# Head mixing without rotation: products from PSUM, shares normalised before weighting, the sum over heads on TensorE

**Profile.** The page is one execution under the profiler, slowest core; times in us unless marked ns, Lnnn a source line. Parts: engine busy times, 40 slices in busy tenths (PEclk is TensorE's granted clock), DMA queues, the critical chain, the costliest instruction groups (busy, mean ns, idle before and its releaser), DMA issues. The chain is left out here.

```text
span 2473.8 us, 39683 instructions
## 1 busy us (share of the span) xinstructions
PE 1779.9 (72%) x10236; PEld 979.0 (40%) x10236; DVE 1473.9 (60%) x2831; ACT 975.3 (39%) x2201; POOL 860.2 (35%) x860
## 2 busy tenths in 40 slices
PE   3391489989998998999349089997545454559998
PEld 3281145545554554555338034443212221224443
DVE  4021256656665665666402156664999999956666
ACT  1150146556664665656025044443111111124444
POOL 2404513323332332323230510111867777721110
PEclk9996579999999998999569589998555555569999
DMA  5123642442424334243512300001000000010000
GB/s 164 53 68 83 148 87 54 92 89 45 79 54 80 68 77 79 54 79 66 139 53 66 104 20 17 8 17 51 0 26 13 13 13 13 8 45 17 17 17 13
DMA packets 169333, 135.40 MB, mean 55 GB/s; under 512 B 15281, under 2 KB 162156, under 8 KB 167116
## 3 DMA queue, kind: packets, MB, share of 16 engines
q1 hardware_dynamic: 165080, 125.01, 22.0%
q0 software_dynamic: 4096, 8.40, 1.2%
HBM read 75.13 MB, written 57.41 MB: 54 GB/s over the span
## 5 line engine op out<-in xcount | busy, mean ns | idle before, releaser
L1540 DVE TENSOR_REDUCE s_row_max<-s_s_psum 128x1 f32<-128x384 f32 (+3 forms) x735 | 453.3, 639 | 223.0 <-PE s_s_psum L1345 212.3
L1469 ACT ACTIVATE s_prob<-s_sT_psum 128x512 f32<-128x512 f32 (+3 forms) x1040 | 398.4, 444 | 231.1 <-PE s_sT_psum L1359 223.2
L1343 PE MATMUL s_s_psum<-s_ks,s_qs 96*128 96x128 bf16 (+3 forms) x1070 | 293.5, 307 | 32.1 <-DMA s_ks<-s_stack 13.5
L1357 PE MATMUL s_sT_psum<-s_qs,s_ks 99*128 99x512 bf16 (+3 forms) x1040 | 293.0, 305 | 32.4 <-issue 25.2
L1359 PE MATMUL s_sT_psum<-causal_k,ident 128*128 128x128 bf16 x1040 | 221.3, 221 | 0.0
L1345 PE MATMUL s_s_psum<-causal_q,ident 128*128 128x128 bf16 x1070 | 212.3, 224 | 0.0
L194 POOL TENSOR_TENSOR s_var_eps<-s_mean_var,eps 128x4 f32<-128x4 f32 x37 | 7.4, 200 | 577.3 <-DVE s_mean_var L187 577.3
L1745 POOL TENSOR_TENSOR s_weighted<-s_prob,s_raw 128x2048 f32<-128x2048 f32 x33 | 180.3, 5465 | 66.8 <-ACT s_prob L1811 66.8
L1371 PE MATMUL s_pv_psum<-s_prob,s_va 128*32 128x512 f32 (+3 forms) x2072 | 197.0, 446 | 0.0
L1343 PEld LDWEIGHTS s_s_psum<-s_ks,s_qs 96*128 96x128 bf16 x1070 | 104.8, 99 | 193.7 <-issue 162.3
L743 PE MATMUL s_u_psum<-s_xT,s_w_up 128*128 128x512 f32 x328 | 170.6, 602 | 3.2 <-DVE s_gated L919 3.2
(11 more groups left out here) (201 smaller groups left out, 3374.1 us busy)
## 6 DMA issues: line engine op xcount, KB each, us to landing
s_stack<-s_parts SPq DMA_DIRECT2D x80, 192.0 KB, 2.8
s_qs<-s_stack SPq DMA_DIRECT2D x40, 384.0 KB, 9.5
s_ks<-s_stack SPq DMA_DIRECT2D x40, 384.0 KB, 10.9
s_stack<-s_parts SPq DMA_DIRECT2D x80, 128.0 KB, 2.8
s_x_in<-x_after SPq DMA_DIRECT2D x38, 256.0 KB, 2.9
s_w<-in_L_ffn_w SPq DMA_DIRECT2D x32, 256.0 KB
x_after<-s_x_out SPq DMA_DIRECT2D x24, 256.0 KB, 3.1
s_xs<-sorted_x SPq DMA_DIRECT2D x46, 128.0 KB, 2.1
```

What stands on the lines that cost most here:

```text
L1343: last = mm(out, qs[0:ROWS, par, c, pair, hp, qt * P:(qt + 1) * P], ks[0:ROWS, par, c, pair, 0:W], start=True, stop=True)
L1357: last = mm(out, ks[0:ROWS + 3, par, c, pair, kt * P:(kt + 1) * P], qs[0:ROWS + 3, par, c, pair, hp, q0:T], start=True, stop=True)
L1469: nc.scalar.activation(prob[:, (4 * kt + i) % 8, q0:T], sT_psum[:, i, q0:T], ACT.Exp, scale=SCALE)\
L1540: nc.vector.tensor_reduce(row_max[:, g % 2, 4 * qt + heads[0]:4 * qt + heads[-1] + 1], scores, AX.X, ALU.max)\
```

**Starting point.**

| what | value |
|---|---|
| time, median of 3 runs (range) | 2477.66 us (2474.03 to 2478.52) |
| span of the profiled execution | 2473.8 us (it has no time of its own beside this span) |
| head mixing, from the store that ends the stage before to the first load of the stage after | 1708.1 to 2178.3 us |
| one token tile inside a batch, from the start of L1785 to its next start (1886.25 to 1898.79) | 12.54 us |
| 1850 to 1900 us: busy PE, DVE, ACT, POOL | 22.30, 48.63, 6.78, 38.82 of 50.00 us |
| 1850 to 1900 us: granted TensorE clock | 0.50 |

**Reference program.**

```python
q = (x @ Wq + bq).reshape(B, T, 16, 8)
kv = ((x @ Wdown + bdown) @ Wup + bup).reshape(B, T, 16, 16)
k, v = jnp.split(kv, 2, axis=-1)
q = apply_rope(q)          # turns pairs of features by an angle that depends on the token t alone
k = apply_rope(k)          # the same angle for the k of the same token
att = softmax(jnp.einsum('bthd,btgd->bthg', q, k) / jnp.sqrt(8.), axis=-1)
out = jnp.einsum('bthg,btgd->bthd', att, v).reshape(B, T, 128)
return out @ Wout + bout   # x = x + this, where the x that goes in above is layernorm(x)
```

**Modification.** The rotation goes, with its table and the swapped halves of q, k and their biases. q is no longer copied: VectorE multiplies it out of PSUM with k in SBUF. The exponentials are divided by their sum before they weight v, and the shares are stored with g outermost. GpSimd's product is laid out g, h, d. The sum over g becomes 16 matmuls against the identity that accumulate in PSUM, which also transposes the result. All loops over batches are written out, and the order of the work on each engine changes.

```diff
-    QW, KW = 2 * W, 3 * W
+    KW = 2 * W
 # GpSimd
-                    tt(turned[:, k], raw[:, j, 0:4 * W], rope[:, j, :], ALU.mult).then_inc(turned_ready, 1)
-                    tt(rotated[:, k].rearrange("p (x w) -> p x w", x=2), halves[:, :, 0, :], halves[:, :, 1, :], ALU.add)
-                    p_ = prob[:, k].rearrange("p (h o g) -> p h o g", h=H, o=1).broadcast_to([P, H, DH, H])
+                    pool.wait_ge(share_ready, n + 1)
+                    if n >= 2:
+                        pool.wait_ge(headsT_in_psum, n - 1)
+                    p_ = share[:, k].rearrange("p (g h o) -> p g h o", g=H, o=1).broadcast_to([P, H, H, DH])
+                    v_ = kv[:, j, W:2 * W].rearrange("p (g o d) -> p g o d", o=1, d=DH).broadcast_to([P, H, H, DH])
+                    nc.gpsimd.tensor_tensor(weighted[:, k].rearrange("p (g h d) -> p g h d", g=H, d=DH), p_, v_, ALU.mult)
 # TensorE
+                def project(n):
+                    if n >= 2:
+                        pe.wait_ge(score_step, 3 * (n - 2) + 1)
+                        pe.wait_ge(kv_ready, n - 1)
+                    mm(q_psum[:, k, 0:W], xT[:, par, own], w_q[:, :], start=True, stop=False)
+                    mm(q_psum[:, k, 0:W], ones_row[:, :], b_q[:, :], start=False, stop=True)
+                    mm(kv_psum[:, k, 0:KW], latent[:, par, own], w_kv[:, :], start=True, stop=True).then_inc(projected, 1)
-                    nc.tensor.transpose(headsT_psum[:, 0:P], heads_out[:, k, :], ident[:, :]).then_inc(headsT_in_psum, 1)
+                def mix(n):
+                    pe.wait_ge(weighted_ready, n + 1)
+                    for g in range(H):
+                        last = mm(headsT_psum[:, 0:P], weighted[:, k, g * W:(g + 1) * W], ident[:, :],
+                                  start=(g == 0), stop=(g == H - 1))
+                    last.then_inc(headsT_in_psum, 1)
+                for n in range(NT):
+                    if j == 1 and b + 1 < NB:
+                        turn_x(b + 1)
+                    if n + 2 < NT:
+                        project(n + 2)
+                    if j == 1 and b + 1 < NB:
+                        compress(b + 1)
+                    if n > 0:
+                        finish(n - 1)
+                    mix(n)
+                finish(NT - 1)
 # ScalarE
-                    nc.scalar.activation(raw[:, j, 0:QW], q_psum[:, k, 0:QW], ACT.Copy)
-                    nc.scalar.activation(raw[:, j, QW:QW + KW], kv_psum[:, k, 0:KW], ACT.Copy).then_inc(raw_ready, 1)
+                    nc.scalar.activation(kv[:, n % J, :], kv_psum[:, n % 2, 0:KW], ACT.Copy).then_inc(kv_ready, 1)
+                for n in range(NT):
+                    ...
+                    if n + 2 < NT:
+                        store_kv(n + 2)
+                    ...
+                    if n + 1 < NT:
+                        exps(n + 1)
+                    store_heads(n)
 # VectorE, in compare
-                    q = rotated[:, k, 0:W].rearrange("p (h o d) -> p h o d", h=H, o=1).broadcast_to([P, H, H, DH])
-                    key = rotated[:, k, W:2 * W].rearrange("p (o g d) -> p o g d", o=1, d=DH).broadcast_to([P, H, H, DH])
+                    q = q_psum[:, k, 0:W].rearrange("p (h o d) -> p h o d", h=H, o=1).broadcast_to([P, H, H, DH])
+                    key = kv[:, n % J, 0:W].rearrange("p (o g d) -> p o g d", o=1, d=DH).broadcast_to([P, H, H, DH])
 # VectorE, add_up becomes normalise
-                    mix.after(nc.vector.tensor_reduce(mixed[:, :], weighted[:, k].rearrange("p (x g) -> p x g", g=H), AX.X,
-                                                      ALU.add))
+                    part.after(nc.vector.tensor_reduce(total[:, :], prob[:, k].rearrange("p (h g) -> p h g", h=H), AX.X,
+                                                       ALU.add))
+                    part.after(nc.vector.reciprocal(inv_total[:, :], total[:, :]))
+                    nc.vector.tensor_tensor(share[:, k].rearrange("p (g h) -> p h g", g=H),
+                                            prob[:, k].rearrange("p (h g) -> p h g", h=H), along(inv_total[:, :], H),
+                                            ALU.mult).then_inc(share_ready, 1)
+                for n in range(NT):
+                    if j == 0 and b + 1 < NB:
+                        st.norm_stats(dve, b + 1, (b + 1) % 2)
+                    if n + 1 < NT:
+                        compare(n + 1)
+                    normalise(n)
+                    if n >= 2:
+                        add_residual(n - 2)
```

More of the change, by code:

```diff
@@ L1640, in head_mixing_stage @@
         sb, ps, sem, misc, xT, NB = st.sb, st.ps, st.sem, st.misc, st.xT, st.NB
-        w_q = sb("w_q", [P, QW], F32)
+        NT = NB * J
+        w_q = sb("w_q", [P, W], F32)
         w_kv = sb("w_kv", [R + 1, KW], F32)
@@ L1644, in head_mixing_stage @@
         w_o = sb("w_o", [P, D], F32)
-        b_q = sb("b_q", [1, QW], F32)
+        b_q = sb("b_q", [1, W], F32)
         ones_row = sb("ones_row", [1, P], F32)
@@ L1648, in head_mixing_stage @@
         b_out = sb("b_out", [1, D], F32)
[L1649 removed]
         latent = sb("latent", [R + 1, 2, T], F32)
[L1651 to L1653 removed]
+        kv = sb("kv", [P, J, KW], F32)
         products = sb("products", [P, H * H * DH], F32)
@@ L1658, in head_mixing_stage @@
         prob = sb("prob", [P, 2, H * H], F32)
-        weighted = sb("weighted", [P, 2, H * DH * H], F32)
+        share = sb("share", [P, 2, H * H], F32)
+        weighted = sb("weighted", [P, 2, H * H * DH], F32)
         total = sb("total", [P, H], F32)
         inv_total = sb("inv_total", [P, H], F32)
-        mixed = sb("mixed", [P, W], F32)
-        heads_out = sb("heads_out", [P, 2, W], F32)
         headsT = sb("headsT", [P, 2, P], F32)
@@ L1674, in head_mixing_stage @@
         projected = sem("projected")
-        raw_ready = sem("raw_ready")
-        turned_ready = sem("turned_ready")
-        rotated_ready = sem("rotated_ready")
+        kv_ready = sem("kv_ready")
         score_step = sem("score_step")
@@ L1680, in head_mixing_stage @@
         prob_ready = sem("prob_ready")
+        share_step = sem("share_step")
+        share_ready = sem("share_ready")
         weighted_ready = sem("weighted_ready")
-        mix_step = sem("mix_step")
-        heads_ready = sem("heads_ready")
         headsT_in_psum = sem("headsT_in_psum")
@@ L1698, in _ @@
                     st.load_early(sp, to, w[k])
-                for to, k in ((rope[:, :, :], "rope"), (w_o[:, :], "Wo"), (b_out[:, :], "bout")):
+                st.load_x(sp, 1, 1)
+                for to, k in ((w_o[:, :], "Wo"), (b_out[:, :], "bout")):
                     st.load_weight(sp, to, w[k])
-                st.load_x(sp, 1, 1)
-                def batch(b, par, ahead):
-                    if ahead is not None:
+                for b in range(NB):
+                    par = b % 2
+                    if b + 2 < NB:
@@ L1706, in batch @@
                         sp.wait_ge(st.x_hat_ready, b + 1)
[L1707 to L1710, removed]
+                        st.load_x(sp, b + 2, par)
+                    if b >= 2:
+                        sp.wait_ge(st.x_out_free[par], 16 * (b // 2))
                     sp.dma_start(st.x_out[:, par], src[b].rearrange("(j p) d -> p j d", p=P)).then_inc(res_loaded[par], 16)
-                    sp.wait_ge(st.residual_free, b + 2)
@@ L1713, in batch @@
-                    sp.sem_inc(st.tick, 1)
-                    st.store_x(sp, b, par)
-                for par in range(2):
[L1717 to L1723, removed]
+                    if b >= 1:
+                        sp.wait_ge(out_free, J * b)
+                        st.store_x(sp, b - 1, 1 - par)
@@ L1725, in _ @@
+                sp.wait_ge(out_free, J * NB)
+                st.store_x(sp, NB - 1, (NB - 1) % 2)
+                for par in range(2):
+                    sp.wait_ge(st.x_out_free[par], 8 * NB)
             @block.gpsimd
             def _(pool):
[L1727 to L1732, removed]
-                    tt(turned[:, k], raw[:, j, 0:4 * W], rope[:, j, :], ALU.mult).then_inc(turned_ready, 1)
[L1734 to L1737, removed]
@@ L1748, in body @@
[L1748 to L1754, removed]
-                st.norm_apply(pool, 0, 0)
[L1757 to L1761, removed]
@@ L1762, in _, with weigh @@
-                two_batches(pool, NB // 2, body)
+                def weigh(n):
+                    k, j = n % 2, n % J
+                    pool.wait_ge(share_ready, n + 1)
[3 more added lines that the diff above has]
+                    v_ = kv[:, j, W:2 * W].rearrange("p (g o d) -> p g o d", o=1, d=DH).broadcast_to([P, H, H, DH])
+                    nc.gpsimd.tensor_tensor(weighted[:, k].rearrange("p (g h d) -> p g h d", g=H, d=DH), p_, v_, ALU.mult)\
+                        .then_inc(weighted_ready, 1)
@@ L1764, in _ @@
+                st.norm_apply(pool, 0, 0)
+                for n in range(NT):
+                    b, j = divmod(n, J)
```

(178 more changed lines are left out.)

10 lines of the change are left out of this document (removed).

**Predicted.** Head mixing was taken as bound by VectorE, partly standing still behind GpSimd. A 20 us loop over two tiles would save 32 x 3.3 us less a 13 us tail, about 95 us: 2385 us, range 2355 to 2490.

**Effect.** New time over old: 0.945, so faster.

The kernel takes 2341.34 us (median of 4 runs, 2332.98 to 2343.95) against 2476.7 us before in the same runs: a ratio of 0.945 (95% interval 0.9437 to 0.9462), 135 us less.

What follows compares the result with a forecast made beforehand.

Steps and rivals of the forecast that it cites:

- What bounds the kernel before: VectorE, partly standing still: Head mixing, 470 us, 12.5 per tile: VectorE nearly always busy, partly standing still; products 2.29 us alone, 7.50 beside GpSimd's weighting.
- Products from PSUM run beside GpSimd: Head mixing: with q from PSUM the products run beside GpSimd, so compare costs the first tile's 5.5 us.
- VectorE falls to about 7.5 us per tile, and a loop over two tiles sets the pace: Head mixing: VectorE, 1.15 us of normalising included, stops setting the pace; weigh, mix, project, copy, compare, normalise do.
- The loop is 20 us, 10 per tile: Head mixing at full clock: 5.4 + 5.8 + 1.3 + 0.4 + 5.5 + 1.15 and some 0.4 us of handoffs.
- Mix, the sum over g on TensorE, 5.8 us at full clock: Mix in head mixing: 11.7 us at half clock from 0.73 us per 128-column matmul, about 5.8 at full clock.
- The clock rises and stays: TensorE in head mixing: busy some 8 of 10 us per tile; the loop's 20 us assume full clock.
- The branch with 0.50 throughout: TensorE stays at half clock, 16.4 us per tile: stage 100 us longer, 2575 us; slower as a whole got 0.20.
- The stage gains 32 x 3.3 us less a longer tail of 13: Head mixing: 3.3 us saved on each of 32 tiles, less some 13 us of longer tail: about 95 us.
- The tail forecast: End of head mixing: the last weigh, mix and finish, some 13 us, make the tail longer.

**Why the forecast had the direction and the mechanism, and missed the size.**

Main cause: VectorE no longer stands still while GpSimd reads. Its instructions with two SBUF operands and GpSimd's took turns before. By the difference between their mean and undisturbed durations this was 137 us of VectorE's time in the stage (63 in the products, 69 in the division, 5 in the subtraction). The stage became 137.6 us shorter and the kernel 135 us faster. That the figures are so close is in part chance: VectorE also lost the 72.8 us of sums over g, and nearly as much, 68.1 us, came back as waits for k and v.

Five runs bear on it. With VectorE adding up over g again, in the old layout (weighting 5.43 us, sum 2.28), and all else changed, the kernel took 2334.2 us against 2341.34, so the gain does not need the sum on TensorE. In that run projection also stood three tiles ahead of the sums instead of two; with that order and the sum on TensorE it was 2272.87 us. So in the kernel after, the sum's 72.8 us went into the longer loop. With q taken through SBUF again 27 us came back, a copy of 0.28 us per tile included. With the rotation alone removed from the kernel before 27 us went, and with the faster layout of the weighting alone 44 us. No run moves the division ahead of the weighting by itself, or writes out the loops by itself: what each of these gave is not shown.

Point by point:

- *What bounds the kernel before: VectorE, partly standing still.* Right: by the sum above some 4.3 us of the 13.52 us of an average tile (137 / 32). The prediction gave this no figure of its own.
- *Products from PSUM run beside GpSimd.* Right: 2.286 us each, side by side with the weighting.
- *VectorE falls to about 7.5 us per tile, and a loop over two tiles sets the pace, since projection stands behind the sum on TensorE.* Right. With projections one tile earlier the kernel took 2272.87 us, VectorE's 68.1 us of waiting for k and v inside the stage were gone, and VectorE, 97% busy, took 7.3 us per tile.
- *The loop is 20 us, 10 per tile.* Here the main step failed: a term of the sum was mis-sized. The weighting was put in at its old 5.4 us although the change lays it out anew; it takes 3.72 us, 16 x 1.7 = 27 us less over the stage. The likely reason is that v is read with a step of 4 bytes instead of 32. The slower sum on TensorE (next point) took some 7 us of it back. Measured is 9.39 us per tile, and 32 x 0.61 = 20 us of the miss.
- *Mix, the sum over g on TensorE, 5.8 us at full clock.* Mis-sized in both directions. At full clock it takes 3.84 us, since 32 matmul passes in a row follow each other faster than the isolated pairs that it was worked out from. The first sum of each pair starts after 2.7 us of idle TensorE at half clock and takes 6.7 and 5.8 us in turn, 6.2 on average. That one is on the loop, some 0.4 us per pair more than assumed.
- *The clock rises and stays.* Half right: 0.80 to 0.84 on average between 1760 and 2040 us, not 1.00; with projections one tile earlier, when TensorE was busy 45 to 47 of 50 us, 0.91 to 0.97. The branch with 0.50 throughout did not happen.
- *The stage gains 32 x 3.3 us less a longer tail of 13.* Both terms were mis-sized. The 3.3 us imply 13.3 us per tile before, beside the 12.5 that the prediction names (a tile inside a batch); the average tile was 13.52 (7 us). And the ends got shorter, not longer: the stage outside its 32 tiles went from 470.2 - 432.6 = 37.6 us to 332.6 - 300.6 = 32.0. The tail forecast is there (11.4 us from the start of the last weighting, 2033.79, to the end of the last output, 2045.21), but what the kernel before spends at its ends was set at nothing. Its first products begin 22.6 us after the stage's start, and 18.7 us in the kernel after. Its loop runs two tiles too far: VectorE forms 34 products for 32 tiles, and the last output waits behind the 34th comparison (2168.02 to 2174.52 us). That is 13 + 5.6, some 19 us.

Together 20 + 7 + 19 = 46 us. The prediction's own terms give 32 x 3.3 - 13 = 93 us, which it rounded up to 95; the measured gain in the stage (137.6) is 45 us more.

**What to carry to other kernels.**

An engine that is 97% busy may be standing still inside its instructions: compare the mean of each group with the shortest of its form, and add up the difference before pricing a change. Where VectorE and GpSimd overlap, give VectorE one operand from PSUM; here that, with the copy it saves, was worth 27 us. And work moved to a less busy engine is worth only what the order of that engine's queue lets through: the 16 matmuls paid only once the projection that later work waited for stood ahead of them (68 us).

**What the runs showed of the hardware that was not expected.**

A VectorE reduction of 2048 float32 to 128 took 2.28 us with neighbouring elements and 3.60 us with a step of 512 bytes. GpSimd's product of 2048 elements took 5.4 or 4.06 us in the kernel before and 5.43 or 3.72 us in the kernel after with the sum on VectorE, each time by the layout alone. Sixteen float32 matmuls of 128 columns that accumulate took 3.84 us at full clock, 0.24 us each, where two in a row at half the clock, in the kernel before, had started 0.73 us apart.
